# An RK4 integration stage: tanh's argument kept in one PSUM bank, with differences of stages added by TensorE

## What was changed

The bank of a slot isn't overwritten in a turn: the first product starts it, and each of the following 15 adds to it, so that it holds the next argument, and tanh reads the bank. To move the argument from one stage to the next, TensorE multiplies differences: t1, t2 - t1 and 2 t3 - t2 with (dt/2) WbWa, and u = t4 - 2 (2 t3 - t2) + t1 with (dt/6) WbWa. VectorE forms these differences from tiles in SBUF: for each step one t2 - t1, one 2 t3 - t2, one x and one u. For the last product (with Wb, in a freshly started bank) the sum over all stages is built up by GpSimd (from u, the last t1 and the sum of t3) and by VectorE. VectorE's arguments, ScalarE's copy of the first z, GpSimd's t2 + t3 and the old u fall away. One turn of a slot has 18 VectorE instructions where it had 24, 6 on GpSimd where it had 7, one less on ScalarE, and the same 17 products. The diff is cut to its core; semaphores, declared names and the store loop are left out.

```diff
@@ setup, VectorE
             dve.wait_ge(m_done, 1)
-            st.link(v_.tensor_copy(r["WbWa"][:, :], pa[:, 0:128]))
+            st.done(v_.tensor_scalar(r["WbWa_half"][:, :], pa[:, 0:128], DT / 2, None, ALU.mult))
+            st.link(v_.tensor_scalar(r["WbWa_sixth"][:, :], pa[:, 0:128], DT / 6, None, ALU.mult))
...
@@ ode_nodes, buffers
-        z0 = ph.sbs("z0", [128, G], n=OSL)
-        zs = ph.sbs("zs", [128, G], n=OSL)
-        z = ph.sbs("z", [128, G], n=OSL)
         tk = [ph.sbs(f"t{k + 1}_", [128, G], n=OSL) for k in range(4)]
-        tt = ph.sbs("tt", [128, G], n=OSL)
+        tk3 = ph.sbs("t3b", [128, G], n=OSL)
+        d = ph.sbs("d", [128, G], n=OSL)
+        x = ph.sbs("x", [128, G], n=OSL)
+        u = [ph.sbs(f"u{k}_", [128, G], n=OSL) for k in range(2)]
         ut = ph.sbs("ut", [128, G], n=OSL)
-        v = ph.sbs("v", [128, G], n=OSL)
-        u = ph.sbs("u", [128, G], n=OSL)
+        s3 = ph.sbs("s3", [128, G], n=OSL)
         yt = ph.sbs("yt", [128, G], n=OSL)
...
+        def third(s, n):
+
+            return (tk[2] if n % 2 == 0 else tk3)[s]
...
@@ GpSimd
             def stage(i, beat, s):
-                if place(i, beat, s):
-                    turn, q = place(i, beat, s)
-                    n, k = divmod(q, 4)
-                    if k == 0 and 0 < n < ODE_STEPS:
-                        pool.wait_ge(u_ready[s], turn * ODE_STEPS + n)
-                        pool.wait_ge(t_ready[s], turn * TT + q + 1)
-                        nc.gpsimd.tensor_tensor(out=ut[s][:, :], in0=u[s][:, :], in1=tk[0][s][:, :],
-                                                op=ALU.add).then_inc(ut_ready[s], 1)
-                    if k == 2:
-                        pool.wait_ge(t_ready[s], turn * TT + q + 1)
-                        nc.gpsimd.tensor_tensor(out=tt[s][:, :], in0=tk[1][s][:, :], in1=tk[2][s][:, :],
-                                                op=ALU.add).then_inc(tt_ready[s], 1)
+                if not place(i, beat, s):
+                    return
+                turn, q = place(i, beat, s)
+                n = q // 4
+                if q == 8:
+                    pool.wait_ge(d_ready[s], turn * DD + 6)
+                    nc.gpsimd.tensor_tensor(out=ut[s][:, :], in0=u[0][s][:, :], in1=u[1][s][:, :],
+                                            op=ALU.add).then_inc(ut_ready[s], 1)
+                if q == 12:
+                    pool.wait_ge(d_ready[s], turn * DD + 9)
+                    pool.wait_ge(ut_ready[s], turn * UT + 1)
+                    nc.gpsimd.tensor_tensor(out=ut[s][:, :], in0=ut[s][:, :], in1=u[0][s][:, :],
+                                            op=ALU.add).then_inc(ut_ready[s], 1)
+                if q == 13:
+                    pool.wait_ge(t_ready[s], turn * TT + 13)
+                    pool.wait_ge(ut_ready[s], turn * UT + 2)
+                    nc.gpsimd.tensor_tensor(out=ut[s][:, :], in0=ut[s][:, :], in1=tk[0][s][:, :],
+                                            op=ALU.add).then_inc(ut_ready[s], 1)
+                if n < ODE_STEPS and q % 4 == 2 and n > 0:
+                    pool.wait_ge(t_ready[s], turn * TT + q + 1)
+                    if n > 1:
+                        pool.wait_ge(s3_ready[s], turn * UT + n - 1)
+                    so_far = third(s, 0) if n == 1 else s3[s]
+                    nc.gpsimd.tensor_tensor(out=s3[s][:, :], in0=so_far[:, :], in1=third(s, n)[:, :],
+                                            op=ALU.add).then_inc(s3_ready[s], 1)
 
...
@@ VectorE
-            def arg(turn, s, q):
-                n, k = divmod(q, 4)
-                dve.wait_ge(mm_done[s], turn * MM + q + 1)
-                if q == 1:
-                    dve.wait_ge(z0_ready[s], turn + 1)
-                first = z0[s] if k == 0 or n == 0 else zs[s]
-                v_.scalar_tensor_tensor((zs if k == 0 else z)[s][:, :], pz[s][:, :], (DT / 6, DT / 2, DT / 2, DT)[k],
-                                        first[:, :], ALU.mult, ALU.add).then_inc(z_ready[s], 1)
-
-            def middle(turn, s, n):
-
-                dve.wait_ge(tt_ready[s], turn * ODE_STEPS + n + 1)
-                if n > 0:
-                    dve.wait_ge(ut_ready[s], turn * (ODE_STEPS - 1) + n)
-                before = tk[0][s] if n == 0 else ut[s]
-                v_.scalar_tensor_tensor(v[s][:, :], tt[s][:, :], 2.0, before[:, :], ALU.mult, ALU.add).then_inc(v_ready[s], 1)
-
-            def total(turn, s, n):
+            def second(turn, s, n):
+                dve.wait_ge(t_ready[s], turn * TT + 4 * n + 2)
+                v_.tensor_tensor(d[s][:, :], tk[1][s][:, :], tk[0][s][:, :], ALU.subtract).then_inc(d_ready[s], 1)
+
+            def fourth(turn, s, n):
+                dve.wait_ge(t_ready[s], turn * TT + 4 * n + 3)
+                v_.scalar_tensor_tensor(d[s][:, :], third(s, n)[:, :], 2.0, tk[1][s][:, :],
+                                        ALU.mult, ALU.subtract).then_inc(d_ready[s], 1)
+                dve.wait_ge(d_ready[s], turn * DD + 3 * n + 2)
+                first = tk[0][s]
+                if n == ODE_STEPS - 1:
+                    dve.wait_ge(ut_ready[s], turn * UT + UT)
+                    first = ut[s]
+                v_.scalar_tensor_tensor(x[s][:, :], d[s][:, :], -2.0, first[:, :], ALU.mult, ALU.add).then_inc(x_ready[s], 1)
+
+            def step(turn, s, n):
+                if n == ODE_STEPS - 1:
+                    dve.wait_ge(s3_ready[s], turn * UT + UT)
+                    dve.wait_ge(x_ready[s], turn * XX + n + 1)
+                    v_.scalar_tensor_tensor(x[s][:, :], s3[s][:, :], 6.0, x[s][:, :], ALU.mult, ALU.add).then_inc(x_ready[s], 1)
                 dve.wait_ge(t_ready[s], turn * TT + 4 * n + 4)
-                dve.wait_ge(v_ready[s], turn * ODE_STEPS + n + 1)
-                v_.tensor_tensor(u[s][:, :], v[s][:, :], tk[3][s][:, :], ALU.add).then_inc(u_ready[s], 1)
+                dve.wait_ge(x_ready[s], turn * XX + n + 1 + (n == ODE_STEPS - 1))
+                if n == 2:
+                    dve.wait_ge(ut_ready[s], turn * UT + 1)
+                v_.tensor_tensor(u[n % 2][s][:, :], x[s][:, :], tk[3][s][:, :], ALU.add).then_inc(d_ready[s], 1)
 
             def end(turn, s):
                 dve.wait_ge(mm_done[s], turn * MM + MM)
@@ -1950,18 +1971,14 @@
                                         ALU.mult, ALU.add).then_inc(y_ready[s], 1)
 
             def stage(i, beat, s):
-                now = place(i, beat, s)
-                if now and 0 < now[1] < TT:
-                    arg(now[0], s, now[1])
-                    if now[1] % 4 == 3:
-                        middle(now[0], s, now[1] // 4)
-                elif now and now[1] == TT:
-                    end(now[0], s)
-
-                p = (s - 1) % OSL
-                then = place(i, beat if s > 0 else beat - 1, p)
-                if then and then[1] % 4 == 3:
-                    total(then[0], p, then[1] // 4)
+                if not place(i, beat, s):
+                    return
+                turn, q = place(i, beat, s)
+                n, k = divmod(q, 4)
+                if q == TT:
+                    end(turn, s)
+                elif k:
+                    (second, fourth, step)[k - 1](turn, s, n)
 
...
@@ TensorE
-            def product(s, w, src):
-                nc.tensor.matmul(pz[s][:, :], r[w][:, :], src[s][:, :], start=True, stop=True).then_inc(mm_done[s], 1)
+            def product(s, w, src, fresh=False):
+                nc.tensor.matmul(pz[s][:, :], r[w][:, :], src[s][:, :], start=fresh, stop=True, skip_group_check=not fresh).then_inc(mm_done[s], 1)
 
             def stage(i, beat, s):
                 if not place(i, beat, s):
                     return
                 turn, q = place(i, beat, s)
+                n, k = divmod(q, 4)
                 if q == 0:
                     pe.wait_ge(y0_in[s], i * 16 + 16)
                     if not isinstance(i, int):
                         pe.wait_ge(y_ready[s], i)
-                    product(s, "Wa", y0)
+                    product(s, "Wa", y0, True)
                     if not isinstance(i, int):
                         turn_back(s, i)
-                elif q == 1:
-                    pe.wait_ge(t_ready[s], turn * TT + 1)
-                    pe.wait_ge(z0_ready[s], turn + 1)
-                    product(s, "WbWa", tk[0])
+                elif k == 1:
+                    pe.wait_ge(t_ready[s], turn * TT + q)
+                    product(s, "WbWa_half", tk[0])
+                elif k:
+                    pe.wait_ge(d_ready[s], turn * DD + 3 * n + k - 1)
+                    pe.wait_ge(t_ready[s], turn * TT + q)
+                    product(s, "WbWa_half", d)
                 else:
-                    n, k = divmod(q, 4)
-                    if k == 0:
-                        pe.wait_ge(u_ready[s], turn * ODE_STEPS + n)
-                    else:
-                        pe.wait_ge(t_ready[s], turn * TT + q)
-                    pe.wait_ge(z_ready[s], turn * ZZ + q - 1)
```

(42 more changed lines are left out.)

## What the kernel has to compute

```python
Wa = _spectral_norm(Wo1)
Wb = _spectral_norm(Wo2)
f = lambda y: jnp.tanh(y @ Wa + bo1) @ Wb + bo2
dt = 1.0 / ODE_STEPS          # ODE_STEPS = 4

def rk4_step(y, _):
    k1 = f(y)
    k2 = f(y + 0.5 * dt * k1)
    k3 = f(y + 0.5 * dt * k2)
    k4 = f(y + dt * k3)
    return (y + dt / 6.0 * (k1 + 2.0 * k2 + 2.0 * k3 + k4), None)
h, _ = jax.lax.scan(rk4_step, h, None, length=ODE_STEPS)
```

## Where the time went without the edit

| what | us |
|---|---|
| median of three runs | 7145.38 |
| the profiled execution's own time | 7151.88 |
| span in its trace | 7150.2 |
| TensorE matmul busy in the span | 4140.3 (58%) |
| VectorE busy | 5057.9 (71%) |
| ScalarE busy | 3674.8 (51%) |
| GpSimd busy | 4441.9 (62%) |

### One profiled run, no edit

The page is one execution under the profiler, slowest core; times in us unless marked ns, Lnnn a source line. Parts: engine busy times, 40 slices in busy tenths (PEclk is TensorE's granted clock), DMA queues, the critical chain, the costliest instruction groups (busy, mean ns, idle before and its releaser), DMA issues. The chain is left out here.

```text
span 7150.2 us, 85389 instructions
## 1 busy us (share of the span) xinstructions
PE 4140.3 (58%) x18399; PEld 2834.7 (40%) x18399; DVE 5057.9 (71%) x13980; ACT 3674.8 (51%) x7763; POOL 4441.9 (62%) x4034
## 2 busy tenths in 40 slices
PE   2365268867997889888898840000005554655554
PEld 1143157766886334344343320000004544555332
DVE  5776278868996888888888855545547885887332
ACT  0255145644553666666666644434436665665222
POOL 0177578847884554555555557767767665764677
PEclk9677678877776999999999975555557776777767
DMA  0277865535553000001000026656657884554444
GB/s 8 74 215 211 111 159 179 183 114 155 176 179 121 29 24 30 29 25 34 24 28 31 24 75 194 195 165 203 201 185 259 277 275 157 188 186 140 155 151 132
DMA packets 592074, 947.30 MB, mean 132 GB/s; under 512 B 182168, under 2 KB 386720, under 8 KB 591952
## 3 DMA queue, kind: packets, MB, share of 16 engines
q1 hardware_dynamic: 482144, 700.59, 31.5%
q0 software_dynamic: 109808, 245.44, 12.1%
HBM read 488.06 MB, written 457.66 MB: 132 GB/s over the span
## 5 line engine op out<-in xcount | busy, mean ns | idle before, releaser
L2040 ACT ACTIVATE od_t<-od_z,r_tanh_bias 128x512 f32<-128x512 f32 x1200 | 849.7, 720 | 584.5 <-DVE od_z L1931 551.3
L1983 PE MATMUL od_pz<-od_t,r_WbWa 128*128 128x512 f32 x2400 | 1085.4, 593 | 1.5 <-ACT od_z L2030 1.5
L1910 POOL TENSOR_TENSOR od_tt<-od_t 128x512 f32<-128x512 f32 x400 | 528.8, 1322 | 633.4 <-ACT od_t L2040 633.3
L1983 PEld LDWEIGHTS od_pz<-od_t,r_WbWa 128*128 128x128 f32 x2400 | 455.2, 190 | 579.4 <-issue 534.6
L2209 PE MATMUL hf_pc<-r_tail,r_carry 128*128 128x129 f32 x4 | 1.5, 488 | 1118.8 <-PEq L94 1118.8
L2163 DVE SCALAR_TENSOR_TENSOR h_sums<-h_sums,r_same,h_rows 128x129 f32<-128x129 f32 x792 | 280.8, 355 | 497.1 <-issue 217.5
L1931 DVE SCALAR_TENSOR_TENSOR od_z<-od_pz,od_zs 128x512 f32<-128x512 f32 x900 | 603.8, 682 | 37.4 <-PE od_pz L1983 37.4
L1906 POOL TENSOR_TENSOR od_ut<-od_u,od_t 128x512 f32<-128x512 f32 x300 | 461.6, 1546 | 255.1 <-ACT od_t L2040 246.8
L1082 POOL DMA_INDIRECT ga_rows<-w_g,r_src x396 | 410.2, 1036 | 179.4 <-issue 117.0
L1082 POOL DMA_INDIRECT ga_rows<-w_g,r_src_at x396 | 420.5, 1062 | 124.3 <-issue 116.6
L1082 POOL DMA_INDIRECT hn_rows<-w_p,r_src_at x396 | 394.9, 997 | 158.4 <-issue 112.5
(11 more groups left out here) (637 smaller groups left out, 12661.6 us busy)
## 6 DMA issues: line engine op xcount, KB each, us to landing
w_state<-ga_state SPq DMA_DIRECT2D x66, 884.0 KB, 3.7
w_agg<-h_agg SPq DMA_DIRECT2D x66, 780.0 KB, 7.4
w_p<-h_mean SPq DMA_DIRECT2D x66, 774.0 KB
w_g<-ni_row SPq DMA_DIRECT2D x396, 68.5 KB
w_g<-ga_g SPq DMA_DIRECT2D x33, 816.0 KB
ga_own<-w_te SPq DMA_DIRECT2D x33, 792.0 KB
ga_own<-w_g SPq DMA_DIRECT2D x33, 792.0 KB
h_own<-w_agg SPq DMA_DIRECT2D x33, 780.0 KB
```

The lines of the kernel that those rows point to most:

```text
L1910: nc.gpsimd.tensor_tensor(out=tt[s][:, :], in0=tk[1][s][:, :], in1=tk[2][s][:, :], op=ALU.add).then_inc(tt_ready[s], 1)
L1983: nc.tensor.matmul(pz[s][:, :], r[w][:, :], src[s][:, :], start=True, stop=True).then_inc(mm_done[s], 1)
L2040: nc.scalar.activation(tk[k][s][:, :], (zs if k == 0 else z)[s][:, :], ACT.Tanh, bias=r["tanh_bias"][:, b:b + 1]).then_inc(t_ready[s], 1)
```

## A guess before measuring

TensorE and VectorE were taken to share the limit: TensorE's 16.2 us plus 0.8 us of waits made 17.0 us a slot turn, saving 1.7 to 1.8 us on each of 100, about 175 us: 6970 us, range 6890 to 7060.

## Measured

Run time went up by 2.4%.

The change makes the kernel slower. It takes 7312.94 us (median of four runs, 7297.67 to 7313.1) where the kernel before takes 7142.76 us: a ratio of 1.0235, with a 95% interval from 1.0221 to 1.0249. That lies far above the forecast range, which ended at 7060 us.

The account below looks back on a forecast made before the run.

Parts of the forecast that it names:

- TensorE's own work sets the floor: In the changed stage, TensorE needs 14.6 us for products, 1.0 for w_hop, 0.6 for transposes: 16.2 us a slot turn.
- TensorE had waited for u once in a beat: In the stage before the change, TensorE isn't saturated by its own work and waits for VectorE's u once a beat.
- Fewer VectorE instructions are worth time: In a slot's turn VectorE goes from 24 to 18 instructions, and the argument leaves the loop from product to tanh.
- VectorE's instructions would stay near 0.9 us: VectorE's remaining instructions, mostly reading SBUF, need about 17 x 0.9 + 0.7 = 16.0 us a slot turn.
- Some 0.8 us of waits on top of TensorE's work: Fixed order, with x ahead of the next slot's difference, adds 0.8 us to TensorE's 16.2 us: 17.0 us a turn.
- The way to the other side: GpSimd's sums stretch VectorE's 17 SBUF instructions to about 1.15 us: 20.3 us a turn, about 7300 us; slower: 0.06.

## Review

### Why the prediction was wrong

The forecast was 6970 us, faster by about 175 us; measured were 7312.94 us against 7142.76 us. The main cause is that a VectorE instruction that reads two tiles of SBUF and a GpSimd sum hold each other up, and that the change leaves VectorE almost nothing but such instructions: 17 of 18 in a slot's turn, where there were 8 of 24. With GpSimd's six sums left out the changed kernel took 6873.86 us, about 439 us less, and with the same sums moved to VectorE 6984.3 us, about 329 us less. The sums don't cost by coming late: the trace of the changed kernel lists no wait for one.

- **TensorE's own work sets the floor (right).** It was put at 16.2 us for a turn of one slot. Without GpSimd's sums TensorE was busy in all of 400 us, and a turn took 15.9 us; in the changed kernel this floor wasn't reached. That TensorE had waited for u once in a beat was read too widely from one line: the trace of the kernel before lists 51 such waits, 39.7 us in all, in 400 us that hold about 91 beats (17 beats to four slot turns of 18.7 us).
- **Fewer VectorE instructions are worth time (right, with GpSimd out of the way).** The step was that 18 instructions in place of 24, and the argument out of the loop, let TensorE run closer to its floor. With no sums on GpSimd, the kernel before took 6999.11 us and the changed one 6873.86 us: 125 us gained by the two together.
- **VectorE's instructions would stay near 0.9 us (wrong).** The term was 17 x 0.9 + 0.7 = 16.0 us, with 0.9 us taken from the two kinds of instruction in the kernel before that read two SBUF tiles. Measured were 0.98 us of busy time on average over all 18, so 17.6 us, with single differences of 1.75 us. The 0.9 us was the price among neighbours that the change removes: 16 of 24 instructions read one operand from the bank and took their 0.68 us beside a GpSimd sum too, and only 281 of 656 sums (2400 to 4150 us of the trace) held up a two-tile instruction, which then took 1.18 us on average. After the change 17 of 18 read two tiles, one behind the other, and each of 552 sums (2400 to 4300 us) held one up, which then took 1.67 us on average. By itself this term wouldn't have turned the sign, as 17.6 us is still below the 18.7 us of a turn before.
- **Some 0.8 us of waits on top of TensorE's work (wrong, the larger miss).** A turn took 20.5 us, 4.6 us above the 15.9 us that TensorE needs: 3.6 us in which no matmul ran, and 1.0 us by which TensorE's busy time grew, to 16.9 us. The forecast treated the stretching as a load on VectorE, to be set beside TensorE's; but a stretched difference stands between tanh and product, and TensorE waited for differences in 69.9 of 400 us. That a difference stands in the path isn't the cause by itself: without the sums TensorE waited for none in 400 us, and with the products fed by the tanh itself, so that no difference was waited for, the kernel still took 7234.84 us, and the wait moved to the sum u, which the same stretching delays.
- **The way to the other side was named but given 6%.** It had the right engine pair and a time of about 7300 us. The road was partly another: it asked for a mean of 1.15 us and VectorE as the limit, and what came was a mean of 0.98 us and late operands for TensorE, so that its time fits so well is in part luck.

The Trainium skill, in "SBUF — State Buffer", section "Who interferes with whom", states that a VectorE instruction with two SBUF inputs contends with a GpSimd instruction that reads SBUF, that one with at most one SBUF input outside the 2-port performance modes doesn't, and that this is an exclusive lock. The Trainium skill, in "SBUF — State Buffer", section "Summary: rules for kernel authors", adds that the second one to issue fully blocks until the first finishes. The traces agree: all 552 VectorE instructions that were held up end about 0.55 us after a GpSimd sum's end, and the argument that reads the bank took 682 ns in the kernel with GpSimd's sums and 684 ns without them.

The Trainium skill, in "VectorE: DVE Perf Modes", section "The TRN2 errata", gives (N + 151) / 0.96 ns for a float32 tensor_tensor; for N = 512 that makes 691 ns by estimate. The changed kernel without GpSimd's sums agrees to about 1%, with 683 ns for t2 - t1. There all 17 instructions with two SBUF tiles took 681 to 692 ns in the mean of their kind.

### What to carry to other kernels

Where VectorE and GpSimd work at the same time, count VectorE's instructions by what they read: an operand that is read from SBUF where it was read from PSUM before can cost more than dropping a quarter of the instructions saves. Price an instruction with two SBUF tiles by the GpSimd sum that it may find running (here 1.67 us on average for one that was held up, against 0.69 us), not by its mean among other neighbours, and follow what waits for it. Six sums on a GpSimd that was idle half of the time weren't free: on VectorE, which was busy in 343 of 400 us, the same six cost 110 us over leaving them out (6984.3 - 6873.86), on GpSimd about 439 us.

### What the runs showed of the hardware that wasn't expected

- VectorE and GpSimd fall into strict turns. Three VectorE instructions in a row of 1.64, 1.75 and 1.75 us ended 0.55 us after a GpSimd sum each, and these sums took 1.71 to 1.77 us. In the changed kernel the sums cost 6.2% of the time of the kernel before (1.0235 of it with them, 0.9614 without), in the kernel before, with one sum more in a turn, 2.1% (1 against 0.9794).
- TensorE can run this stage without a gap: 400.00 us busy of 400 (3000 to 3400 us, granted clock 1.00) with a difference formed by VectorE between tanh and product in three of four stages, once each VectorE instruction takes its 0.68 to 0.69 us.
